# Second feed-forward product in two float16 passes, four token tiles at once, with squares summed by contiguous additions

**Profile.** The page is one execution under the profiler, slowest core; times in us unless marked ns, Lnnn a source line. Parts: engine busy times, 40 slices in busy tenths (PEclk is TensorE's granted clock), DMA queues, the critical chain, the costliest instruction groups (busy, mean ns, idle before and its releaser), DMA issues.

```text
span 460.1 us, 8368 instructions
## 1 busy us (share of the span) xinstructions
PE 397.2 (86%) x2538; PEld 174.4 (38%) x2538; DVE 340.1 (74%) x1162; ACT 265.6 (58%) x367; POOL 183.3 (40%) x264
## 2 busy tenths in 40 slices
PE   1796899889999989999898998886799898998985
PEld 0353544522222222222222222211338656776564
DVE  5647386889999999999999999940429478386371
ACT  2564433468788877888887877887572050140410
POOL 6742995034261261532313123121446183272520
PEclk9999899989999999999999999999999999898999
DMA  8454232200000000000100000005514023000001
GB/s 279 143 185 141 50 119 66 92 4 24 2 25 25 25 26 0 26 26 1 48 3 25 24 3 31 29 25 154 134 40 141 26 67 93 23 23 23 23 1 46
DMA packets 23627, 25.76 MB, mean 56 GB/s; under 512 B 5114, under 2 KB 18785, under 8 KB 23458
## 3 DMA queue, kind: packets, MB, share of 16 engines
q1 hardware_dynamic: 22736, 25.01, 16.9%
q10 hardware_dynamic: 850, 0.27, 0.2%
HBM read 12.05 MB, written 6.42 MB: 40 GB/s over the span
## 4 chain that ended last, share of the span: by engine, by line
PE 56%; issue 14%; DVE 13%; POOL 7%; ACT 5%; DMA 3%; SPq 1%; DVEq 0%; POOLq 0%; ACTq 0%
PE ps L1254 17%; PE ps L1297 13%; DVE junk L991 7%; PE ps L1395 7%; PE ps L1170 6%; PE ps L1316 4%; PE ps L1185 4%; PE ps L1384 3%; DVE mpart L991 2%; DMA stq<-r_scr 2%; POOL stq L699 2%; POOL probs L689 2%; POOL stq L641 2%; ACT probs L837 1%; DMA ctx_t<-in_ctx 1%
## 5 line engine op out<-in xcount | busy, mean ns | idle before, releaser
L991 DVE CUSTOM_DVE_ANT_0 junk<-ps,window 128x512 bf16<-128x512 f32 (+3 forms) x448 | 219.7, 543 | 19.8 <-PE ps L1254 17.4
L837 ACT ACTIVATE probs<-ps,scales 128x1024 f32<-128x1024 f32 (+4 forms) x224 | 186.9, 885 | 51.0 <-PE ps L1316 50.2
L1254 PE MATMUL ps<-stk,stq 64*128 64x512 f16 (+3 forms) x448 | 120.3, 329 | 23.8 <-DVE mpart L991 17.7
L664 POOL TENSOR_SCALAR_AFFINE_SELECT probs<-probs 128x256 f32<-128x256 f32 (+3 forms) x160 | 58.4, 369 | 172.4 <-ACT probs L837 171.2
L1316 PE MATMUL ps<-stq,stk 64*128 64x512 f16 (+4 forms) x448 | 98.5, 327 | 7.1 <-ACT probs L837 6.9
L1254 PEld LDWEIGHTS ps<-stk,stq 64*128 64x128 f16 x448 | 36.4, 93 | 153.9 <-DVE mpart L991 141.3
L1297 PE MATMUL ps<-probs,vst 128*17 128x512 f32 (+5 forms) x896 | 92.8, 486 | 0.2
L1395 PE MATMUL ps<-w,stk 128*128 128x257 f32 x256 | 60.8, 397 | 4.4 <-DVE stk L1106 3.4
L1395 PEld LDWEIGHTS ps<-w,stk 128*128 128x128 f32 x256 | 50.4, 199 | 13.5 <-DVE stk L1106 4.2
L855 ACT ACTIVATE stk<-ps 128x512 f32<-128x512 f32 x32 | 19.0, 596 | 32.9 <-PE ps L1384 32.9
L991 DVE DVE_READ_ACCUMULATOR2_ANT mpart<- 128x1 f32 x448 | 36.9, 82 | 0.1
(11 more groups left out here) (133 smaller groups left out, 365.3 us busy)
## 6 DMA issues: line engine op xcount, KB each, us to landing
y_scr<-ystage SPq DMA_DIRECT2D x16, 256.0 KB, 2.0
x_a<-in_x SPq DMA_DIRECT2D x6, 512.0 KB, 6.4
stq<-parts SPq DMA_DIRECT2D x24, 128.0 KB, 2.1
stk<-parts SPq DMA_DIRECT2D x24, 128.0 KB, 2.1
stq<-y_scr SPq DMA_DIRECT2D x8, 256.0 KB
stq<-r_scr SPq DMA_DIRECT2D x8, 256.0 KB
out<-stk SPq DMA_DIRECT2D x8, 256.0 KB, 2.1
wT<-in_x SPq DMA_DIRECT2D x2, 512.0 KB, 5.3
```

Of the source, the lines that this page charges most:

```text
L664: pool.affine_select(out=part, in_=part, compare_op=ALU.is_ge, fill=0.0, base=tok + a + MEM - P * j, pattern=[[0, 2], [1, dw]], channel_mu ...
L837: act.activation(probs[(NS * g + s) % PB][0:rows, 2 * k:2 * k + 2, 0:w], SC[k][0:rows, :, 0:w], ACT.Exp, scale=scales[0:rows, 3:4]).then_i ...
L991: dve.tensor_tensor_reduce(junk[local % MXB][:, 0:w], MX[local % MXB][:, 0:w], window[:, start:start + w], 1.0 / SHIFT, LOWEST, ALU.add, A ...
L1254: pe.matmul(MX[local % MXB][:, 0:w], stq[rows, G, h // 2, qi * P:(qi + 1) * P], stk[rows, G, h // 2, key:key + w], start=True, stop=True). ...
```

**Old kernel.**

| what | value |
|---|---|
| time, median of 3 runs | 465.1 us (463.01 to 470.69) |
| the profiled execution's own time | 461.99 us |
| its span | 460.1 us |
| TensorE busy | 397.2 us (86%) |
| VectorE busy | 340.1 us (74%) |
| ScalarE busy | 265.6 us (58%) |
| GpSimd busy | 183.3 us (40%) |
| mean granted clock of TensorE, share of full speed | 0.983 |

**Task.**

```python
def absmean(W):                       # weights become -1, 0 or +1
    gamma = jnp.mean(jnp.abs(W)) + 1e-6
    Ws = W / gamma
    return jnp.sign(Ws) * jnp.minimum(jnp.round(jnp.abs(Ws)), 1.0)
...
x = x + attention(_layernorm(x), ctx_1024, ...)
h = jnp.einsum('btd,hd->bth', _layernorm(x), absmean(W_fc))   # 256 -> 1024
h = jax.nn.gelu(h, approximate=False)
mu = jnp.mean(h, axis=-1, keepdims=True)
var = jnp.mean((h - mu) ** 2, axis=-1, keepdims=True)
h = (h - mu) * jax.lax.rsqrt(var + 1e-5) * ln_w + ln_b
x = x + jnp.einsum('bth,dh->btd', h, absmean(W_proj))         # 1024 -> 256
```

**Change tried.**

- Twice-written weights: `ln_w` is scaled by a number that brings its largest size near 2^15 and rounded to float16 (`ln16`), so that ternary weight times `ln16` is exact in float16 (`w2t`). The ratio of `ln_w` to its rounded value (`lnx[:, 4]`) goes into the GELU values instead. Column 257 of `w2t` is one, and column 258 holds what the ratio took from the mean. The scale comes out again in the reciprocal root (`span`).
- GELU in two float16 parts: ScalarE writes the high part, VectorE the low part by `scalar_tensor_tensor`. Both lie in buffers of float32 weights that are no longer used.
- The second product takes both parts for four token tiles per hidden tile, into four PSUM banks, tiles 0 to 5 ahead of the transposes and 6 and 7 behind them.
- The squares are summed by one 1024-wide addition on GpSimd and two 1024-wide and one 512-wide additions on VectorE. The chunk is finished four token tiles at a time, in another order of work on VectorE and GpSimd, and the loops over chunks are unrolled.
- The multiplication of the attention output by its reciprocals moves from VectorE to GpSimd for chunks 1 to 3; the normalised tokens are written by another instruction of VectorE.
- GpSimd prepares the weights in the first five groups of heads in place of four.

The diff, cut to its core (blank lines and semaphore declarations are left out):

```diff
@@ -251,16 +258,19 @@
         hi = split[:, 0:KD * CH].rearrange("p (k t) -> p k t", t=CH)
         lo = split[:, KD * CH:2 * KD * CH].rearrange("p (k t) -> p k t", t=CH)
         gel = [stk_words[:, TT * D + j * CH:TT * D + (j + 1) * CH] for j in range(HJ)]
+        gel_hi = wT[:, :, :].rearrange("p j d -> p (j d)").bitcast(F16).rearrange("p (j t) -> p j t", t=CH)
+        gel_lo = w2[:, :, :].rearrange("p j d -> p (j d)").bitcast(F16).rearrange("p (j t) -> p j t", t=CH)
         sq = probs
-        spare = stk_words[:, TT * D + HJ * CH:TT * D + (HJ + 4) * CH].rearrange("p (a t) -> p a t", t=CH)
-        halves = [spare[:, 0, :], spare[:, 1, :]]
+        spare = stk_words[:, TT * D + HJ * CH:TT * D + (HJ + 5) * CH].rearrange("p (a t) -> p a t", t=CH)
+        pair_sum = spare[:, 0:2, :]
         ssq = spare[:, 2, :]
-        moments = [sb(f"moments{i}", [P, 2, 2]) for i in range(2)]
-        msq = [sb(f"msq{i}", [P, 2]) for i in range(2)]
-        ve_h = [sb(f"ve_h{i}", [P, 2]) for i in range(2)]
-        rs_h = [sb(f"rs_h{i}", [P, 2]) for i in range(2)]
-        t1 = spare[:, 3, :].rearrange("p (a d) -> p a d", d=D)
+        t1 = spare[:, 3:5, :].rearrange("p a (b d) -> p (a b) d", d=D)
+        moments = sb("moments", [P, TT, 3])
+        mu = sb("mu", [P, TT])
+        msq = sb("msq", [P, TT])
+        ve_h = sb("ve_h", [P, TT])
+        rs_h = sb("rs_h", [P, TT])
...
@@ -620,18 +635,48 @@
                 pool.wait_ge(fold_own, first + 2)
                 pool.tensor_tensor(dst[:, 0, :], dst[:, 0, :], dst[:, 1, :], ALU.add).then_inc(w2_ready, 1)
+            def norm_weights():
+                pool.wait_ge(ln_norm, 1)
+                own = [3]
+                def after(ins):
+                    own[0] += 1
+                    ins.then_inc(ln_own, 1)
+                    pool.wait_ge(ln_own, own[0])
+                scaled_w, rest, inv, q, ratio, minus = (lnx[:, i, :] for i in (0, 1, 2, 3, 4, 7))
+                after(pool.tensor_tensor(span[:, 1:2], span[:, 0:1], nhalf[:, 0:1], ALU.pow))
+                after(pool.tensor_tensor(span[:, 2:3], span[:, 1:2], minus[:, 0:1], ALU.pow))
+                after(pool.tensor_scalar(scaled_w, lnw[:, :], span[:, 1:2], None, ALU.mult))
+                after(pool.tensor_copy(ln16[:, :], scaled_w))
+                after(pool.tensor_tensor(rest, scaled_w, ln16[:, :], ALU.subtract))
...
+                after(pool.tensor_scalar(ratio, q, 1.0, None, ALU.add))
+                after(pool.tensor_tensor(inv, ratio, minus, ALU.pow))
+                after(pool.tensor_tensor(q, q, inv, ALU.mult))
+                after(pool.tensor_scalar(w2t[:, :, D + 1], q, -FINE, None, ALU.mult))
             def weights_work(g):
                 if g == 0:
+                    norm_weights()
                     pool.wait_ge(wt_read, 2 * KD)
-                    pool.tensor_tensor(w2[:, :, 0:D], wT[:, :, :], each_row(lnw), ALU.mult).then_inc(w2_ready, 1)
+                    pool.tensor_tensor(w2t[:, :, 0:D], wT[:, :, :], each_row(ln16[:, :]), ALU.mult).then_inc(w2_ready, 1)
                 elif g == 1:
-                    pool.wait_ge(w2_ready, 1)
-                    pool.tensor_tensor(wT[:, :, :], wT[:, :, :], each_row(lnb), ALU.mult).then_inc(w2_ready, 1)
+                    pool.tensor_tensor(w2[:, :, :], wT[:, :, :], each_row(lnx[:, 0, :]), ALU.mult).then_inc(w2_ready, 1)
                 elif g == 2:
                     pool.wait_ge(w2_ready, 2)
+                    pool.tensor_tensor(wT[:, :, :], wT[:, :, :], each_row(lnb[:, :]), ALU.mult).then_inc(w2_ready, 1)
+                elif g == 3:
+                    pool.wait_ge(w2_ready, 3)
                     fold_rows(fold, w2, 0)
-                elif g == 3:
+                elif g == 4:
                     fold_rows(wT, wT, 2)
             def with_bias(n):
...
@@ -679,9 +724,16 @@
             pool.wait_ge(cc_read, 2)
-            def hidden_deviations(n, pair):
-                pool.wait_ge(ve4, 2 * n + pair + 1)
-                pool.tensor_tensor(rs_h[pair][:, :], ve_h[pair][:, :], nhalf[:, 0:2], ALU.pow).then_inc(rs4, 1)
+            def multiply(n):
+                pool.wait_ge(c_ld, 16 * 2 * KD * (n + 1))
+                pool.wait_ge(pj_full, 2 * n)
+                pool.tensor_tensor(ynT, yraw, rwide, ALU.mult).then_inc(ynT_ready, 1)
+            def hidden_deviations(n):
+                pool.wait_ge(ve4, n + 1)
+                pool.tensor_tensor(rs_h[:, :], ve_h[:, :], nhalf[:, :], ALU.pow).then_inc(rs_own, 1)
+                pool.wait_ge(rs_own, n + 1)
+                pool.tensor_scalar(rs_h[:, :], rs_h[:, :], span[:, 2:3], None, ALU.mult).then_inc(rs4, 1)
             def squares(n):
                 for j in range(HG):
...
@@ -689,30 +741,28 @@
                     pool.tensor_tensor(sq[0][:, j, :], gel[j], gel[j], ALU.mult).then_inc(sq_ready[0], 1)
             def add_squares(n):
-                pool.wait_ge(ssq_ready, 2 * n + 2)
-                pool.tensor_tensor(ssq[:, :], halves[0][:, :], halves[1][:, :], ALU.add).then_inc(ssq_sum, 1)
+                pool.wait_ge(sq_ready[0], HG * n + HG)
+                pool.tensor_tensor(sq[0][:, 0:2, :], sq[0][:, 0:2, :], sq[0][:, 2:4, :], ALU.add).then_inc(quarter, 1)
             def with_c2(n):
-                if not_first(n):
+                if n > 0:
                     pool.wait_ge(o_ready, TT * n)
                 pool.tensor_tensor(x2c[:, :, :], x2[:, :, :],
                                    c2[:, :].rearrange("p (o d) -> p o d", o=1).to_broadcast([P, TT, D]),
                                    ALU.add).then_inc(x2c_ready, 1)
-            squares(0)
-            with_c2(0)
-            with pool.Fori(1, NC) as n:
-                with_bias(n)
-                add_squares(n - 1)
-                deviations(n)
-                hidden_deviations(n - 1, 0)
-                hidden_deviations(n - 1, 1)
+            for n in range(NC):
+                if n > 0:
+                    deviations(n)
+                if n + 1 < NC:
+                    multiply(n + 1)
+                    with_bias(n + 1)
+                if n > 0:
+                    hidden_deviations(n - 1)
                 squares(n)
                 with_c2(n)
-            add_squares(NC - 1)
-            hidden_deviations(NC - 1, 0)
-            hidden_deviations(NC - 1, 1)
+                add_squares(n)
+            hidden_deviations(NC - 1)
         @block.scalar
...
@@ -848,17 +898,26 @@
             save(NG - 1, 1)
+            def gelu(n, j):
+                act.wait_ge(fc_full, HJ * n + j + 1)
+                act.activation(gel[j], FC[j % 2], ACT.Gelu).then_inc(gel_ready, 1)
+            def high_gelu(n, j):
+                act.wait_ge(gel_ready, HJ * n + j + 1)
+                act.activation(gel_hi[:, j, :], gel[j], ACT.Copy, scale=lnx[:, 4, j:j + 1]).then_inc(hi_gel, 1)
             def hidden(n):
-                for j in range(HJ + 1):
-                    if j < HJ:
-                        act.wait_ge(fc_full, HJ * n + j + 1)
-                        act.activation(gel[j], FC[j % 2], ACT.Gelu).then_inc(gel_ready, 1)
-                    if j > HG:
-                        act.wait_ge(gel_ready, HJ * n + j)
-                        act.activation(sq[1][:, j - 1 - HG, :], gel[j - 1], ACT.Square).then_inc(sq_ready[1], 1)
+                for j in range(0, HJ, 2):
+                    gelu(n, j)
+                    gelu(n, j + 1)
+                    high_gelu(n, j // 2)
+                for j in range(HJ // 2, HJ):
+                    high_gelu(n, j)
+                for j in range(HG, HJ):
+                    act.activation(sq[1][:, j - HG, :], gel[j], ACT.Square).then_inc(sq_ready[1], 1)
             hidden(0)
-            with act.Fori(1, NC) as n:
+            for n in range(1, NC):
                 high_parts(n, LN)
                 hidden(n)
...
@@ -1073,63 +1134,76 @@
                 dve.tensor_scalar(ve[:, :], mv[:, :, 1], LN_EPS, None, ALU.add).then_inc(ve3, 1)
                 dve.wait_ge(rs3, n + 1)
                 for tt in range(TT):
-                    dve.tensor_scalar(xn[:, tt, :], x2[:, tt, :], mv[:, tt, 0:1], rs[:, tt:tt + 1],
-                                      ALU.subtract, ALU.mult).then_inc(xn3, 1)
+                    dve.scalar_tensor_tensor(xn[:, tt, :], x2[:, tt, :], mv[:, tt, 0:1],
+                                             rs[:, tt:tt + 1].to_broadcast([P, D]), ALU.subtract, ALU.mult).then_inc(xn3, 1)
             def low_parts(n, bank):
                 for k in range(KD):
                     dve.wait_ge(hi_ready, KD * n + k + 1)
                     dve.tensor_tensor(lo[:, k, :], bank[:, k, :], hi[:, k, :], ALU.subtract).then_inc(lo_ready, 1)
-            def sum_squares(n, half):
-                dve.wait_ge(sq_ready[half], HG * n + HG)
-                dve.tensor_reduce(halves[half][:, :], sq[half][:, :, :].rearrange("p j t -> p t j"), AX.X,
-                                  ALU.add).then_inc(ssq_ready, 1)
```

(178 more changed lines are left out.)

**Estimate beforehand.** TensorE and VectorE were taken to bound the feed-forward chunks, about 26 us each after the change. From 465.1 us, 14.4 and 4 were saved and 3 given back: about 450 us, range 434 to 459.

**After the run.** New time over old: 1.0143, so slower.

The changed kernel takes 470.81 us (median of 4 runs, 470.42 to 482.33), the kernel before 467.89 us beside it (median of 4, 463.01 to 470.93). The ratio is 1.0143, with a 95% interval of 1.0087 to 1.0198; it goes by the executions in the chip's faster state alone, and so without 482.33 us of the changed kernel and 470.69 and 470.93 us of the kernel before, whose other two took 465.10 and 463.01 us. The profiled execution took 470.42 us, with a span of 468.7 us.

What follows compares the result with a forecast made beforehand.

Steps and rivals of the forecast that it cites:

- the price of the collisions: VectorE subtractions and output operations meeting GpSimd's squares and two 1024-wide additions: 3 us more a chunk.
- one instruction that had taken 1.18 us for 0.48: Earlier profile's operation beside GpSimd work, 1.18 us in place of 0.48; basis for the 3 us.
- the forecast had 5.2: Eight added VectorE subtractions a chunk, some 5.2 us unhindered; the next normalisation waits for all of them.
- the move: Scaling of the attention output moves to GpSimd; named without a cost of its own.
- The weights' preparation: Weight preparation on GpSimd in the first attention group gives back about 3 us.
- saves 18.4 us in the chunks: Feed-forward chunks: 4.8 us saved three times, 14.4, and about 4 more in the last chunk.
- The second product: TensorE in float16: 64 products of 258 columns take about 7.5 us a chunk; some 7.5 us go.
- The additions that sum the squares: VectorE: three contiguous additions, about 3.2 us, replace 7.4 us of reductions a chunk.
- The chain without collisions: About 26 us a chunk, 3 for collisions included: first product's ScalarE and VectorE work 14.5, normalisation 6, rest 5.5.
- The strongest rival named beforehand: Each subtraction waits out a 1.35 us GpSimd square, eight times 2.0 us a chunk; about 480 us; slower had 5%.

**Why the prediction was wrong.**

The forecast was 450 us, 3% faster, with a range of 434 to 459. The kernel took 470.8 us, 1.4% slower than before (ratio 1.0143, 1.0087 to 1.0198).

**Main cause.** The change puts VectorE and GpSimd to work at the same time on the chain that sets each feed-forward chunk, and their elementwise instructions shut each other out. With GpSimd's wide instructions of the chunks cut to 8 columns and its preparation of the weights moved ahead of attention, and every VectorE, ScalarE and TensorE instruction kept, the kernel took 439.1 us in place of 470.8 (ratio to the kernel before 0.9492 for 1.0143). The chunks took 97.0 us in that run, 122.5 in the changed kernel and 121.6 in the one before. VectorE was busy for 69.6 us of them in place of 102.4, with the same instructions; the 32.8 us less are 22.1 in the subtractions for the GELU's low parts, 8.3 in the normalised tokens and 2.3 in the output operations. In return it waited 7.3 us longer, mostly for ScalarE's copies. What the change should bring was there, and about 25 us of it went into this waiting.

**Where the forecast failed: the price of the collisions.** It put subtractions and output operations together at 3 us more a chunk, 12 in all, from one instruction that had taken 1.18 us for 0.48. In the trace the 32 subtractions took 44.8 us where 32 x 0.74 are 23.7, so 21 us more; the 16 output operations took 9.0 us, and 6.7 with GpSimd's wide instructions cut, so 2.3 more. The size was wrong because the sample was a collision with one square of 1.35 us. In chunks 1 to 3 two subtractions each met GpSimd's 1024-wide additions, of 2.3 to 2.8 us, which the forecast named and priced like a square: they took 2.8 to 2.95 us each, over 2 us too much. In chunk 0 one subtraction started during GpSimd's second square, and took 7.5 us, until two more squares, the addition of c2 and the addition of the squares were done as well. Without any collision eight subtractions take 5.9 us a chunk, and the forecast had 5.2.

**A collision that the forecast left out.** The instruction for the normalised tokens stands directly ahead of the transposes, and the multiplication moved to GpSimd starts in the same moment, since GpSimd has it directly behind the reciprocal root for which VectorE waits. Four instructions took 5.8 us in place of 1.7 in two of the chunks (13.3 us for 12 against 5.0). With multiplication and bias addition cut to 8 columns the kernel took 460.9 us (ratio to the kernel before 0.9941, 0.9913 to 0.9969), about 2% less than the changed kernel. The forecast names the move and gives it no cost. It took an instruction off VectorE that had taken 1.46, 1.47 and 1.91 us, and with the bias addition behind it made the tokens 4.2 us longer in two chunks. Putting that VectorE instruction back to its old form changed nothing (471.2 us; still up to 2.43 us for 0.41), so it is not the form.

The Trainium skill, on the page "SBUF — State Buffer" in its section "Who interferes with whom", says that VectorE shares a port pair with GpSimd as an exclusive lock, taken by two-operand instructions against GpSimd's reads and by `tensor_scalar` in a two-port mode. The traces agree that both forms are held up (2.56 and 2.43 us where 0.48 and 0.41 are the time alone), and go further: one subtraction waited out several GpSimd instructions. No run here shows whether `tensor_scalar` was in that mode.

**The weights' preparation, mis-sized.** The forecast gave 3 us back for it. Fifteen small GpSimd instructions took 8 us (103.5 to 111.7 us) between two causal selections, and the trace shows the first product of chunk 0, where the feed-forward part begins, at 346.2 us in place of 338.5. Moved into GpSimd's idle time ahead of attention, they let it start at 338.6 again; that kernel took 466.0 us (ratio to the kernel before 1.0060, 1.0027 to 1.0092). The step that failed was the 3 us, for which the forecast shows no working: the 3.6 us instruction behind the fifteen already stood at that place in the kernel before, and they came on top of it almost in full.

**The sum of the misses.** The forecast saves 18.4 us in the chunks and gives 3 back ahead of them. By the two profiled executions the chunks were 19.3 us longer than that and the part ahead of them 4.7 us. The collisions beyond the 12 us allowed for are 11 us and those of the tokens 8, which is the size of the first; not every microsecond of them need have stood on the chain.

**What was right.** The second product: in the trace 48 products run at 0.11 us spacing at full clock, so the 64 of a chunk would take 7.1 us where 7.5 were forecast. The additions that sum the squares: 3.1 us a chunk for 3.2. The chain without collisions, in the main: 26 us less the 3 for collisions is 23 a chunk, and the run with GpSimd's wide instructions cut shows 23.7, 24.5 and 22.8, and 26.0 for the last. The four together are 97.0 us, where the forecast without its 12 us for collisions comes to 91.2. The strongest rival named beforehand, subtractions that wait out GpSimd's squares and a time of 480 us, had the right mechanism and came nearer than the forecast; the subtractions averaged 1.45 us, not its 2.0.

**TensorE's clock took a part as well.** While TensorE waited 7.0 us and then 1.8 us for the tokens of chunk 2, its granted clock fell, and the 16 second products right behind took 3.44 us where 0.11 us spacing gives 1.8. Stretches of the changed kernel, with TensorE's granted clock as the last column but two:

```profile
390.00:407.00 17.00, 7.67 (x57) 5.83 (x57) 15.64 (x22) 2.35 (x5) 8.82 (x5) 0.82 0.36 94
407.00:411.70 4.70, 4.70 (x27) 3.67 (x27) 3.87 (x5) 1.08 (x2) 0.00 (x0) 0.57 0.01 2
411.70:420.00 8.30, 8.09 (x37) 3.43 (x37) 6.65 (x14) 6.70 (x12) 6.22 (x6) 1.00 0.00 0
```

Behind the wait it was 0.57, near the lower of the two levels (1.2 GHz of 2.4), though TensorE was busy throughout. Over the four chunks the mean granted clock was 0.86, after 0.96 in the kernel before, and 0.94 with GpSimd's wide instructions cut. No run separates the clock from the waits that led to it, so its share of the loss stays open.

**What to carry to other kernels.**

Before elementwise work moves to GpSimd, or VectorE work is added beside it, look for which of their instructions will overlap on the chain, and price each by the whole of what GpSimd has queued there, not by its own length. Work freed on TensorE is worth only what the next chain allows: here the chain was one of VectorE. Small preparatory instructions belong where an engine is idle; fifteen of 128x8 elements or less took 8 us here, of which two reciprocals by power took 1.7 us each.

**What the runs showed of the hardware that was not expected.**

- The exclusion is uneven. GpSimd's four squares took 4.03 us beside the longest wait and 4.93 us at worst, while one VectorE subtraction took 7.53 us for 0.74. In other places VectorE and GpSimd took turns instruction by instruction: four token instructions took 5.83 us beside two of GpSimd, and a subtraction took 2.95 us beside an addition of 2.36 us. Why one case differs from the other is open.
- `tensor_scalar` on float32 with per-row scalars and one SBUF operand is held up too: 2.43 us for 0.41 beside GpSimd's multiplication and bias addition.
- VectorE's reductions of one SBUF operand did not wait: in the kernel before, two of them took 7.43 us together beside two 1024-wide GpSimd additions (406.2 to 413.6 us) and 7.38 us where GpSimd was idle for most of the time (436.1 to 443.4 us). The additions that replaced them can be held up: one took 3.18 us for 1.22 in a run where it met GpSimd's multiplication.
- Reciprocals and roots by power on GpSimd grow with the elements of a row: 0.57 us for 128x1, 1.02 for 128x4 and 1.68 for 128x8, where a multiplication of 128x8 took 0.20.
